# A four-layer graph network: the dense work between gather passes moved into the passes

**Profile.** How to read it: one execution, slowest core, us unless ns; L and a number is a source line. 1 busy time by engine, 2 the same in 40 slices (tenths; PEclk the granted TensorE clock), 3 DMA queues, 4 the chain that set the end, 5 groups by cost and what they waited for, 6 DMA issues and landing times.

```text
span 16004.3 us, 178689 instructions
## 1 busy us (share of the span) xinstructions
PE 8340.6 (52%) x36107; PEld 6651.6 (42%) x36108; DVE 6705.9 (42%) x28070; ACT 3204.5 (20%) x6861; POOL 10796.3 (67%) x10310
## 2 busy tenths in 40 slices
PE   5644444744444544444544444444445777777777
PEld 3344444333333333333433333333334555555555
DVE  8622222255555433333333332455554344444442
ACT  3433333200000200000200000100001444444442
POOL 0177777277777377777377776677773588888882
PEclk8755555855555755555655555555555777777775
DMA  2333333622111311111211112333332566666665
GB/s 102 133 105 105 105 105 104 232 58 52 52 52 52 110 52 52 52 52 52 69 52 52 52 52 54 97 102 103 104 102 75 102 118 118 117 118 118 117 118 122
DMA packets 1088004, 1436.96 MB, mean 90 GB/s; under 512 B 208381, under 2 KB 695444, under 8 KB 1087916
## 3 DMA queue, kind: packets, MB, share of 16 engines
q0 software_dynamic: 545712, 825.63, 24.3%
q1 hardware_dynamic: 539764, 606.72, 13.0%
q10 hardware_dynamic: 2484, 4.15, 0.1%
HBM read 1101.27 MB, written 334.40 MB: 90 GB/s over the span
## 4 chain that ended last, share of the span: by engine, by line
POOL 54%; issue 23%; DMA 11%; PE 5%; DVE 4%; ACT 2%; POOLq 1%; DVEq 0%; ACTq 0%; SPq 0%
POOL scratch L748 25%; POOL rows L748 23%; DMA agg_dram<-acc,sum_row 9%; POOL agg_dram L734 5%; DMA table_dram<-tab_s 2%; DVE rows L1414 1%; PE ps L1239 1%; PE ps L1238 1%; PE ps L1281 1%; DVE scratch L1400 1%; PE ps L1276 1%; PE ps L1269 0%; ACT xn_h L973 0%; POOLq L392 0%; PE ps L1257 0%
## 5 line engine op out<-in xcount | busy, mean ns | idle before, releaser
L748 POOL DMA_INDIRECT rows<-table_dram,row_st x4160 | 3971.1, 955 | 1330.3 <-issue 1266.3
L748 POOL DMA_INDIRECT scratch<-table_dram,row_st x4160 | 3971.9, 955 | 1267.6 <-issue 1267.6
L1053 PE MATMUL ps<-tab_s,rows 128*128 128x128 f32 x8320 | 2112.3, 435 | 3073.2 <-DMA rows<-table_dram,row_st 2926.5
L1053 PE MATMUL ps<-scratch 128*128 128x128 f32 x8320 | 2113.3, 435 | 3027.5 <-DMA scratch<-table_dram,row_st 2954.8
L1053 PEld LDWEIGHTS ps<-tab_s,rows 128*128 128x128 f32 x8320 | 1831.4, 324 | 3350.2 <-issue 1827.5
L1053 PEld LDWEIGHTS ps<-scratch 128*128 128x128 f32 x8320 | 1832.2, 324 | 3304.7 <-issue 1961.5
L1500 DVE TENSOR_TENSOR acc<-ps,acc 128x128 f32 x2080 | 608.1, 292 | 6036.9 <-PE ps L1053 5831.9
L734 POOL DMA_INDIRECT agg_dram<-acc,sum_row x1664 | 2653.3, 1595 | 531.8 <-issue 387.9
L814 ACT ACTIVATE row_st<-row_i 128x16 int32 (+1 forms) x520 | 112.2, 216 | 9193.0 <-PE ps L1053 9146.7
L1544 DVE TENSOR_SCALAR scratch<-ps,rw_st 128x128 f32<-128x128 f32 x3328 | 1094.5, 406 | 76.4 <-DVE etype L1569 39.9
L1544 DVE TENSOR_SCALAR tab_s<-ps,rw_st 128x128 f32<-128x128 f32 x3328 | 1094.4, 405 | 21.4 <-DVE etype L1569 17.3
(11 more groups left out here) (208 smaller groups left out, 11156.1 us busy)
## 6 DMA issues: line engine op xcount, KB each, us to landing
scratch<-in_src_row SPq DMA_DIRECT2D x832, 256.0 KB, 3.6
table_dram<-tab_s POOLq DMA_DIRECT2D x200, 640.0 KB, 3.2
scratch<-type_dram SPq DMA_DIRECT2D x416, 256.0 KB, 3.4
scratch<-in_dst_row SPq DMA_DIRECT2D x416, 256.0 KB
rows<-table_dram,row_st POOLq DMA_INDIRECT x4160, 2.5
scratch<-table_dram,row_st POOLq DMA_INDIRECT x4160, 2.5
scratch<-table_dram SPq DMA_DIRECT2D x416, 64.0 KB
agg_dram<-acc,sum_row POOLq DMA_INDIRECT x1664
```

The lines of the kernel that those rows point to most:

```text
L748: pool.indirect_dma_start(row_banks[bank][:, u, :], None, table_dram[p["rels"]], bass.IndirectOffsetOnAxis(ap=row_st[:, bank, u:u + 1], ax ...
L1053: mm = pe.matmul(ps[bank][:, q * P:(q + 1) * P], rows[:, u, :], hot[:, u, :], start=u % QUAD == 0, stop=u % QUAD == QUAD - 1)
```

**Timings so far.**

- time, median of 3: 16001.35 us (16001.15 to 16008.89)
- profiled execution, its own time: 16006.31 us
- its span in the trace: 16004.3 us
- GpSimd busy: 10796.3 us (67%)
- TensorE busy: 8340.6 us (52%)
- VectorE busy: 6705.9 us (42%)
- ScalarE busy: 3204.5 us (20%)
- mean granted TensorE clock: 0.594 of full speed

**Task.**

```python
def _layernorm(x, axis=-1, eps=1e-05):
    m = jnp.mean(x, axis=axis, keepdims=True)
    v = jnp.var(x, axis=axis, keepdims=True)
    return (x - m) / jnp.sqrt(v + eps)
...
    h = jnp.maximum(_layernorm(x, axis=-1), 0.0)
    x = x + _L0_gnn_ref(h, ...)   # two rgcn layers: mean per relation of x[src] @ w_rel, + x @ root + bias
    h = jnp.maximum(_layernorm(x, axis=-1), 0.0)
    x = x + _L1_gnn_ref(h, ...)   # relu(segment_sum((h @ w[rel])[src] * norm, dst))
    h = jnp.maximum(_layernorm(x, axis=-1), 0.0)
    x = x + _L2_gnn_ref(h, ...)   # two sage layers: agg @ Wl.T + bl + h @ Wr.T, batch norm, @ fcW.T
    h = jnp.maximum(_layernorm(x, axis=-1), 0.0)
    x = x + _L3_gnn_ref(h, ...)   # (h @ W)[src] * filter(edge_attr), segment_sum, two dense layers
```

**Change tried.** The dense stages of layers 1 to 4 are cut into steps and put into the pass that makes their sums (`walk` with `flow`): four groups are a block, and in block f + 3 superblock f is finished, chunk after chunk, since the edges are sorted by destination and its sums are complete by then. 23 of the 25 superblocks go through that way; the last two run after the pass (`tail`). ScalarE copies all chunks out of PSUM, one bank for layers 1 and 2, and SyncE stores them. Each layer's table has memory of its own, since the next table is written while the present one is read. `acc` is reset in place (`flow_keep`, `flow_init`) and the large memset is gone. The zeroing of `agg_dram` moves from SyncE's queue in layer 1 to ScalarE's queue, ahead of pass 3's first group. A check at the start finds whether the destinations allow this schedule; if not, every pass is walked once per window of nodes, as before with destinations that are spread too far. The merged counting is as before apart from names.

```diff
+BLOCK = 4
+LAG = 3
+FLOWS = (1, 2, 3, 4)
...
+    nblocks = ngroups // BLOCK
+    in_pass = max(min(nblocks - LAG, nsb - 2), 0)
...
-        table_dram = {r: nc.dram_tensor(f"table{r}_dram", (nacc * r, P), F32).ap() for r in (NREL, 3, 1)}
+        table_dram = [nc.dram_tensor(f"table{k}_dram", (nacc * p["rels"], P), F32).ap() for k, p in enumerate(DENSE) if has_table(p)]
...
+        out_st = {k: [kept, late[2], late[0], late[1]] for k in FLOWS}
+        out_st[1] = [kept, late[2], flat(xs), scratch[:, spare:spare + BANK]]
+        ROOT = {1: 6, 3: 2, 4: 2}
+        BANKS = {1: [6], 2: [6], 3: [6, 3], 4: [6, 3]}
+        ROOT_LATE = {1: 2, 3: 2, 4: 2}
+        BANKS_LATE = {1: [3, 4, 5, 6], 2: [6, 3], 3: [6, 3], 4: [6, 3]}
...
+        def walk(e, body, flow=False):
+
+            def block(b, f):
+                for kk in range(BLOCK):
+                    g = b * BLOCK + kk
+                    body(g, kk % 2, b * 2 + kk // 2, isinstance(g, int) and g == 0, isinstance(g, int) and g == ngroups - 1,
+                         None if f is None else (f, kk))
+
+            if flow and in_pass:
+                block(0, None)
+                with e.Fori(0, LAG - 1) as i:
+                    block(i + 1, None)
+                ends = LAG + in_pass == nblocks and ngroups == nblocks * BLOCK
+                if in_pass - ends:
+                    with e.Fori(0, in_pass - ends) as f:
+                        block(f + LAG, f)
+                if ends:
+                    block(nblocks - 1, in_pass - 1)
+                for g in range((LAG + in_pass) * BLOCK, ngroups):
+                    body(g, g % 2, g // 2, False, g == ngroups - 1, None)
+                return
...
+            def flow_load(k, f, t):
+
+                sp.wait_ge(s_x_new, so_far(reps, k, has_x, t) + 1)
+                settle(sp)
+                sp.dma_start(xs[:], x_dram[DENSE[k]["xin"]][:, bass.ds(f, 1)].rearrange("p s j c -> p (s j) c")
+                             ).then_inc(s_x_in, 16)
+                sp.wait_ge(s_x_new, so_far(reps, k, has_x, t) + 2)
+                settle(sp)
+                sp.dma_start(x_dram[DENSE[k]["xout"]][:, bass.ds(f, 1)].rearrange("p s j c -> p (s j) c"), xn[:]
+                             ).then_inc(s_x_out, 16)
+
+            def flow_store(k, f, t, c):
+
+                p = DENSE[k]
+                table = table_dram[k].rearrange("(s j p r) c -> p s j (r c)", j=4, p=P, r=p["rels"])
+                j, (a, b) = c // len(cuts(p)), cuts(p)[c % len(cuts(p))]
+                sp.wait_ge(c_evac, chunks_so_far(reps, k, t) + (c + 5))
+                settle(sp)
+                sp.dma_start(table[:, bass.ds(f, 1), j, a:b].rearrange("p s w -> p (s w)"), out_st[k][c % 4][:, 0:b - a]
+                             ).then_inc(c_out[c % 4], 16)
+
...
+                            if at is not None and at[1]:
+                                f, kk = at
+                                t = sp.snap(r * in_pass + f)
+                                for c in range(4 * (kk - 1), 4 * kk):
+                                    flow_store(1, f, t, c)
+
+                        walk(sp, load_types, 1 in FLOWS)
...
-                if k == 1:
-                    sp.wait_ge(add_done, quads_before(reps, 2) + 4)
-                    for agg in agg_dram:
-                        sp.dma_start(agg[0:nsb * 4 * P].rearrange("(r p) c -> p r c", p=P),
-                                     zeros[:, :].unsqueeze(1).broadcast_to([P, nsb * 4, P])).then_inc(zeroed, 16)
-                    sp.wait_ge(add_done, quads_before(reps, 3) + 4)
-                    sp.dma_start(etype[:, :].bitcast(I32), d["type"]).then_inc(late_in, 16)
...
+            def flow_y(k, f, t, adds):
+
+                p = DENSE[k]
+                act.wait_ge(add_done, adds)
+                if has_upd(p):
+                    act.wait_ge(s_upd, so_far(reps, k, has_upd, t) + 1)
+                else:
+                    act.wait_ge(c_mm, chunks_so_far(reps, k, t) + 1)
+                    act.wait_ge(s_root, so_far(reps, k, has_root, t) + 1)
+                settle(act)
+                act.activation(yT[:], acc[:, bass.ds(f * SB, SB)], ACT.Copy if p["src"] == "copy" else ACT.Relu
+                               ).then_inc(s_y, 1)
...
+            def flow_evac(k, t, c, banks):
+
+                p = DENSE[k]
+                a, b = cuts(p)[c % len(cuts(p))]
+                act.wait_ge(c_mm, chunks_so_far(reps, k, t) + (c + 2))
+                act.wait_ge(c_out[c % 4], chunks_so_far(reps, k, t) * 4 + (16 * (c // 4) + 16))
+                act.activation(out_st[k][c % 4][:, 0:b - a], ps[banks[c % len(banks)]][:, 0:b - a], ACT.Copy
+                               ).then_inc(c_evac, 1)
+
+            def flow_step(k, r, f, kk):
+
+                t = act.snap(r * in_pass + f)
+                if kk == 0:
+                    flow_y(k, f, t, adds_before(reps, k, r, f))
+                if has_ln(DENSE[k]):
+                    if kk == 1:
+                        flow_norm(k, t)
+                    if kk == 2:
+                        flow_hT(k, t)
+                    here = range(4) if kk == 3 else ()
+                else:
+                    here = range(4 * (kk - 1), min(4 * kk, n_chunks(DENSE[k]))) if kk else ()
+                for c in here:
+                    flow_evac(k, t, c, BANKS[k])
+
+            def flow_tail(k, f, t):
...
+                if pn == 3:
+                    for agg in agg_dram:
+                        act.dma_start(agg[0:nsb * 4 * P].rearrange("(r p) c -> p r c", p=P),
+                                      zeros[:, :].unsqueeze(1).broadcast_to([P, nsb * 4, P])).then_inc(zeroed, 16)
...
+                        if at is not None:
+                            flow_step(pn, r, *at)
+
+                    walk(act, stage, pn in FLOWS)
...
+            def flow_chunk(k, t, c, banks):
+
+                p = DENSE[k]
+                j, (a, b) = c // len(cuts(p)), cuts(p)[c % len(cuts(p))]
+                source = flow_source(k, t) if c == 0 else hT_s if has_ln(p) else yT
+                if c == 0 and has_root(p):
+                    pe.wait_ge(s_init, so_far(reps, k, has_root, t) + 1)
+                pe.wait_ge(c_evac, chunks_so_far(reps, k, t) + (c - len(banks) + 5))
+                pe.matmul(ps[banks[c % len(banks)]][:, 0:b - a], source[:, j * P:(j + 1) * P], W[p["table"]][:, a:b],
+                          start=True, stop=True).then_inc(c_mm, 1)
+
...
+            def flow_step(k, r, f, kk, q):
+
+                p = DENSE[k]
+                if has_ln(p):
+                    if (kk, q) not in ((0, 0), (1, 1), (2, 0), (2, 1), (2, 2), (2, 3)):
+                        return
+                    t = pe.snap(r * in_pass + f)
+                    if kk == 0:
+                        flow_update(k, t)
+                    elif kk == 1:
+                        flow_turn(k, t)
+                    else:
+                        if q == 0 and has_root(p):
+                            flow_root(k, t, ROOT[k], BANKS[k])
+                        flow_chunk(k, t, q, BANKS[k])
+                elif kk * 4 + q < n_chunks(p):
+                    t = pe.snap(r * in_pass + f)
+                    flow_chunk(k, t, kk * 4 + q, BANKS[k])
+                    if kk * 4 + q == n_chunks(p) - 1:
+                        flow_root(k, t, ROOT[k], BANKS[k])
...
+                    if at is not None:
+                        flow_step(pn, r, *at, q)
...
+                if k in FLOWS:
+                    t = pe.snap(reps * in_pass)
+                    pe.wait_ge(c_evac, chunks_so_far(reps, k, t) + 4)
+                    if has_root(p):
+                        pe.wait_ge(s_init, so_far(reps, k, has_root, t) + 1)
+                    settle(pe)
+                    tail(pe, reps, lambda f, t: flow_tail(k, f, t))
...
+            def flow_keep(k, f, t, adds):
+
+                acc_f = acc[:, bass.ds(f * SB, SB)]
+                dve.wait_ge(add_done, adds)
+                dve.wait_ge(s_y, so_far(reps, k, has_src, t) + 2)
+                settle(dve)
+                dve.tensor_scalar(acc_f, acc_f, keep, bias_once, ALU.mult, ALU.add).then_inc(s_keep, 1)
...
+            def flow_x(k, t):
+
+                n = so_far(reps, k, has_ln, t)
+                dve.wait_ge(s_x_in, so_far(reps, k, has_x, t) * 16 + 16)
+                dve.wait_ge(s_x_out, so_far(reps, k, has_xout, t) * 16 + 16)
+                dve.wait_ge(s_h, n + 1)
+                dve.wait_ge(s_upd, so_far(reps, k, has_upd, t) + 2)
+                settle(dve)
+                dve.tensor_tensor(flat(xn), ps[4][:], flat(xs), ALU.add).then_inc(s_x_new, 1)
+                dve.wait_ge(s_x_new, so_far(reps, k, has_x, t) + 2)
+                for j in range(4):
+                    dve.bn_stats(st[:, j, :], xn[:, j, :]).then_inc(s_st, 1)
+                dve.wait_ge(s_st, n * 4 + 4)
+                settle(dve)
+                for j in range(4):
```

(179 more changed lines are left out.)

210 lines of the change are left out of this document (150 added, 60 removed).

**Forecast.** GpSimd's gather rate was taken to bound the passes. From 16001 us, 920 us of dense stages came off and 165 for tails, 80 for zeroing and 150 for pass 1 were added: 15476 us, range 15310 to 15640.

**Effect.** Change in run time: -3.2%.

The kernel took 15486.62 us (15483.6 to 15501.02), against 16001.25 us before in the same comparison: a ratio of 0.968, 95% interval 0.967 to 0.9691, 515 us less. The profiled execution took 15486.08 us, its span is 15484.4 us.

The account below looks back on a forecast made before the run.

Parts of the forecast that it names:

- The gain: Between the passes: GpSimd sets the pace, and the four dense stages, 920 us in sum, move inside the passes.
- What stays exposed: Behind each layer's pass: the last two superblocks stay on the path, 165 us for four tails.
- The zeroing: Ahead of pass 3's first row numbers: ScalarE has to issue the zeroing, which puts 80 us on the path.
- nobody waited for the zeroing: On SyncE before the change: the zeroing held the queue some 97 us and nobody waited.
- Pass 1: In pass 1: late relation rows and chunk bank waits cost 2 to 4 us in three groups of four, 150 us.
- The step that missed: In pass 1: TensorE waits for the single chunk bank, within the 150 us counted there.
- The way to slower: All four passes: in-order ScalarE and TensorE steps delay row numbers over 2.5 us per group, about 16150 us; slower 0.04.

**Why the prediction was right.**

- **The gain.** Forecast: GpSimd's gathers set the pace, and the four dense stages between the passes, 920 us in sum, move under them. Shown: between the passes GpSimd stood 942 us before (353.8, 222.0, 241.7 and 124.8) and 235 after, and passes 2 to 4 still last 2089.3 us each, 1.26 us a gather, with the dense work inside. This is the main cause of the 515 us. With layer 1 alone put back between its passes the kernel took 15568.43 us, 82 more: its gap grew from 44 to 300 us, its pass shrank by 187, and the other gaps stayed. For the other three layers no run puts the stage back; there it rests on the traces, in which the gaps fell by 106, 193 and 98 us and the passes kept their length.
- **What stays exposed.** Forecast 165 us for the last two superblocks of each layer, twice their share of the old stages. Measured 235 us of gaps less 68 of zeroing, 167.
- **The zeroing.** Forecast 80 us, since ScalarE has to issue it ahead of pass 3's first row numbers. Measured 68.00 us of ScalarE's queue. With the same transfers issued by SyncE at the same time the kernel took 15427.63 us, 59 less, and pass 3 did not get longer, so it is the held queue and not the bytes. On this the Trainium skill, page "DMA: Bandwidth & Descriptors", section "Issuing engines are not separate DMA queues", says that initiating on another engine only saves the sequencer's time, "which is usually small relative to the DMA itself". The trace agrees that the engines are shared (gathers land in 6.0 us beside the zeroes, 2.5 without); but here the issue is not small: 22.4 us of a held queue for each of the last three transfers of 6,400 KB, beside a median of 48.0 us to landing, which is why the choice of the engine was worth 59 us. The forecast also had it that nobody waited for the zeroing where it stood before, and that step missed: in the gap behind pass 1 the copies of the dense stage waited 241 us in sum for table stores to land, and 116 us with the same stage between the passes but the zeroing elsewhere, and the gap was 354 us with it and 300 without. So the move cost 68 us in one place and gave back some 54 in another, by these two traces.
- **Pass 1.** Forecast 150 us: the relation rows come late behind the chunk stores, TensorE waits for the single chunk bank, and 2 to 4 us are lost in three groups of four. Measured 187 us, 2276.7 for 2089.4, which is 2.7 us in the mean over the 69 groups in which chunks are stored. The count per group held; 2 to 4 us in 69 groups are 138 to 276 us, and 150 was taken near the low end. The first half of the reason held: SyncE loads the relation rows of the next group only behind the stores of this group's chunks, and in one group ScalarE idled 5.12 us for them and GpSimd 2.65 us for the row numbers behind them. With the first two rows of the next group loaded ahead of the stores, and nothing else changed, the pass took 2090.4 us and the kernel 15303.62.
- **The step that missed** is within that term: I had TensorE waiting for the single chunk bank. In the changed kernel it waits for the relations themselves (7.47 us in the same group), since the look-ups of the next group (the multiplications with the one-hot relations) stand ahead of this group's products. With the look-ups moved behind them the pass took 2192.5 us and the kernel 15408.47: 84 of the 187 us were that order, and only then did waits for the bank come up, 358 us between 1100 and 2700 us. So the size per group was near, but for a reason that was half wrong.
- **Luck in the total.** 15476 us was forecast and 15486.62 measured, closer than the terms. Pass 1 cost 37 us more than forecast; the gaps were 942 us and not 920, whose windows left out 22 us at their edges, and the zeroing cost 68 and not 80, and these two terms made up for 34 of the 37.
- **The way to slower**, in which the in-order steps delay the row numbers in every pass by over 2.5 us in each of 368 groups, was put at about 16150 us; by its own terms, with the 920 us eaten and 165 and 80 us left, it would be 16246. It did not come: passes 2 to 4 have room, and only pass 1, whose relations need loads on the queue that also stores the chunks, ran out of it.

**What to carry to other kernels.**

When one engine paces a loop and stands still between loops, work moved under it is worth its former length, less what cannot move, as long as every other engine keeps its lead: here 942 us of gaps became 235. Check that lead queue by queue, not by busy shares. In an in-order queue, what the next round needs goes ahead of what this round leaves behind: one reordered loop was worth 183 us here. Large transfers belong on a queue whose engine has nothing else to do for as long as the issue holds it, here 68 us, and at a time when no one waits for other stores.

**What was not expected of the hardware.**

- Gathers kept their rate of one per 1.26 us beside the zeroing, with the DMA engines fully busy at 323 GB/s; only their landing went from 2.5 to 6.0 us.
- The issue of one zeroing transfer held its queue 31 to 34 us before, when table stores ran beside it, and 22.4 us in the kernel after, without them. In line with that, the gap with layer 1's dense stage takes 299.9 us once the zeroing has left it, against 353.8 before, and ScalarE and VectorE wait 60 and 56 us there for table stores to land, against 121 and 120. So some 54 us of the gain in that gap would be the moved zeroing's and not the merging's; no run moved the zeroing alone out of the kernel before.
- The granted TensorE clock in pass 1 rose from 0.54 to 0.68, between the levels of 1.2 and 2.4 GHz, though the engine was busy for nearly the same time (752 and 758 us between 1100 and 2700 us). Before, it stopped 319 times in this stretch for gathered rows, 850 us in sum. After, once a group has started, it works for nearly 9 us without a break, and late in that time the products of four gathers take 1.05 us in place of 2.02 to 2.07. That the unbroken work brought the higher clock is argued; no run tests it.
